# A linear-attention block with 64 routed experts on one core: batches written out in a given order, the last two shared-expert batches inside the experts' steps, logits as a three-pass product

## The chip, the core and the metric

The kernel runs on one core of a Trainium2 chip. The metric is device time in microseconds of one execution. The engines are named as in the profile: PE (TensorE, matmuls; PEld its weight loads), DVE (VectorE), ACT (ScalarE), POOL (GpSimd) and SP (SyncE, which here only issues transfers). PEclk is the granted clock of TensorE, 1.00 being 2.4 GHz and 0.50 being 1.2 GHz.

## The reference

The input x has 8 batches of 512 tokens with D = 256 features. Two blocks follow each other, each a normed residual. Cut to what is computed:

```python
# attention: 16 heads of 16 features, linear (no softmax)
q = relu(x @ Wq) / 4;  k = relu(x @ Wk) / 4;  v = x @ Wv;  u = silu(x @ Wu)
kv = einsum('bhlk,bhlv->bhkv', k, v)
out = einsum('bhlk,bhkv->bhlv', q, kv)
out = srms_norm(out) * u;   return out @ Wo
# experts: 64, the 6 highest of each token, at most 128 tokens (slots) an expert
scores = softmax(xf @ gate_w.T);  gate_vals, idx = top_k(scores, 6)
pos = (running count of the expert's tokens) - 1;  keep = pos < 128
h = silu(xe @ w1) * (xe @ w3);  ye = h @ w2            # xe: the tokens of an expert's slots
routed = sum over a token's 6 choices of gate_val * ye[expert, pos] * keep
z = silu(xf @ sw1.T) * (xf @ sw3.T) @ sw2.T            # the shared expert, 352 wide
return routed + z
# the whole
x = x + layernorm(attention(layernorm(x)))
x = x + layernorm(experts(layernorm(x)))
```

## The kernel before, in words

Each engine has its own program, and a stage waits on counting semaphores for its operands and for the buffers that it writes. Every queue runs in its order, so what stands behind a waiting instruction waits too. The residual `resid` of all eight batches stays in SBUF.

**Attention loop.** `steps(engine, body)` calls `body(i)`: the first three iterations (`PEEL`) and the last three are written out, those between run in a `Fori` loop. Iteration i works at once on batch i (queries, keys and values, gates, block products `kv`), i-1 (the heads' outputs, their norm, the output product, the first residual) and i-2 (normed rows, logits, choice, shared expert, table of slots); `live`, `ending` and `deferred` say what is left out or moved in the first and last iterations. After iteration B-1 the iterations B and B+1 drain the last batch, and the last batch's down step of the shared expert stands in the experts' steps. Matmuls on f32 data are made in three passes of fp32r, high and low parts apart (`product`, lines 1123 to 1130): 

```python
nc.tensor.matmul(out_, ah, bh, start=first, stop=False)
nc.tensor.matmul(out_, ah, bl, start=False, stop=False)
last = nc.tensor.matmul(out_, al, bh, start=False, stop=last_)
```

ScalarE makes the high parts (line 505), VectorE the low parts (`lo_part`, line 759) and GpSimd the low parts of the shared expert's hidden rows (line 389). PE's transposes stand at line 1136, its heads' outputs at line 1254. The logits (line 1217) are eight f32 matmuls per batch from an f32 copy of the transposed rows, written straight as tokens by experts. GpSimd adds the residual at line 437; VectorE multiplies the heads' outputs by the gates at line 898 and takes the root of the head norms at lines 829 to 831. The start of VectorE's queue has the statistics of batch 0 (line 782), then the low parts of the first four weights.

**Choice and table.** Per batch VectorE takes the 8 highest scores of a token (MAX8), marks the six chosen (`sel`), PE counts positions with matmuls on a triangular matrix (line 1326), and for all 64 experts the position is cut into a low part (3 bits) and a high part. `onehots` compares both against counters, for each of four tiles (lines 935 and 936), multiplies by the token's number (line 940), and 32 matmuls add up the table `table`, tile by tile (`queue_table`). Behind the last table, `slot_operands`, 16 small matmuls (line 1399) and `index` give `gather_rows` and `scatter_rows`, the row numbers for the experts.

**Experts.** 64 steps: GpSimd gathers an expert's 128 rows (line 454) and scatter-adds its results into two sums in device memory (line 462, `sums[e % 2]`); SP loads weights into 8 rooms; PE makes four products per step:

```python
if e + 1 < E:
    tokens_T(e + 1)              # line 1412
if e < E:
    expert_up(e)                 # line 1422
if e == 0:
    down(B - 1)                  # the last batch's shared expert
if 1 <= e <= E:
    hidden_T(e - 1)              # line 1430
if e >= 2:
    expert_down(e - 2)           # line 1440
```

The PSUM banks of each product alternate by `e % 2`. The shared expert's results of every batch are written as rows into `sums[0]` (so they are added there by the scatters), and `sums[1]` is filled with zeros; the first scatter waits for all eight.

**Final norm.** In 16 parts of two tiles: SP loads both sums, VectorE adds them (line 1097), takes statistics, and adds the residual; ScalarE scales, SP stores.

The kernel is one function of some 1,400 lines; the lines that matter are quoted here and in the diff.

## Time and profile before

| what | value |
|---|---|
| time, median of 3 runs (lowest, highest) | 622.56 us (620.82, 622.78) |
| time of the profiled execution | 625.61 us |
| its span, first to last instruction | 623.7 us |
| mean granted clock | 0.916 |
| PE busy | 483.5 us (78%), PEld 390.8 (63%) |
| DVE, ACT, POOL busy | 322.2 (52%), 307.3 (49%), 312.2 (50%) |
| transfers | 88.13 MB, mean 141 GB/s |

The stages by their marks in the timeline: a full batch of the loop lasts from one group of heads' outputs (141.99) to the next (179.64); the loop's last residual starts at 282.52; the first gather of an expert is issued at 349.25, the first scatter at 367.38 and the last at 568.63; the rest is the final norm. The views used below are the page with the shares, the busy time of every engine in a stretch (windows), the instructions of an engine in order of time (timeline; consecutive like instructions are one row with their count, and the brackets tell how long the engine stood idle before and who released it) and the groups by line. Matmuls overlap, so the distance between two starts tells more than the sum of durations.

### The profile page before, as it was taken

The numbers are of one execution on the slowest core, as the hardware profiler recorded it, in microseconds if no ns is written. First come the engines' busy times: TensorE is split into PE (matmuls) and PEld (weight loads), VectorE is DVE, ScalarE is ACT, GpSimd is POOL, SyncE is SP. The second block draws the span as 40 slices with busy tenths as digits, with TensorE's granted clock in tenths as the row PEclk, the third lists the DMA queues.
The fourth block names the chain that finished last, engine by engine and source line by source line (L and its number), as shares of the span: only waits on it lengthen the run. The fifth ranks groups of instructions, "written<-read, shape, count | busy, mean of one in ns | idle before, by whom it ended". The sixth has DMA issues, their size and how long they took to land. (4 is left out here: it accounts for less than half of the span.)

```text
span 623.7 us, 9784 instructions
## 1 busy us (share of the span) xinstructions
PE 483.5 (78%) x2976; PEld 390.8 (63%) x2976; DVE 322.2 (52%) x963; ACT 307.3 (49%) x674; POOL 312.2 (50%) x295
## 2 busy tenths in 40 slices
PE   2998999999999999994778498987788878892000
PEld 1787788898988889893666375655556556661000
DVE  5254788897888988769698110111011011010895
ACT  5555658647566674643642143444343444441343
POOL 4122333342432334224340548778777778784586
PEclk9999999999999999996979598999998899897555
DMA  9910010101001010006104469999999999977794
GB/s 298 372 45 1 1 44 34 44 35 42 0 34 42 34 42 34 15 29 177 44 2 142 122 182 253 275 255 263 266 245 236 250 271 260 252 161 143 233 314 162
DMA packets 60857, 88.13 MB, mean 141 GB/s; under 512 B 5426, under 2 KB 44308, under 8 KB 60820
## 3 DMA queue, kind: packets, MB, share of 16 engines
q1 hardware_dynamic: 48532, 68.79, 34.5%
q0 software_dynamic: 12288, 18.88, 15.2%
q8 instruction: 18, 0.29, 0.2%
q14 instruction: 19, 0.16, 0.1%
HBM read 61.18 MB, written 26.48 MB: 141 GB/s over the span
## 5 line engine op out<-in xcount | busy, mean ns | idle before, releaser
L1084 DVE TENSOR_TENSOR work<-work,bank 128x176 f32<-128x176 f32 x64 | 21.6, 338 | 192.1 <-ACT work L715 192.1
L462 POOL DMA_INDIRECT sums<-work,scatter_rows x64 | 101.5, 1586 | 34.7 <-issue 12.6
L369 POOL TENSOR_TENSOR small<-small,neg_half 128x4 f32<-128x4 f32 (+1 forms) x40 | 42.3, 1057 | 105.2 <-DVE small L788 89.8
L1422 PE MATMUL bank<-work 128*128 128x352 f32 x256 | 92.6, 487 | 0.0
L454 POOL DMA_INDIRECT work<-token_rows,gather_rows x64 | 63.2, 987 | 28.2 <-issue 27.3
L389 POOL TENSOR_TENSOR hT_lo<-work,hT_hi 128x512 fp32r<-128x512 f32 (+1 forms) x24 | 31.7, 1326 | 80.2 <-ACT hT_hi L505 80.2
L1440 PE MATMUL bank<-work 88*128 88x256 f32 x256 | 67.2, 386 | 0.0
L1412 PE MATMUL bank<-ident,work 128*128 128x128 f32 x128 | 27.9, 301 | 38.9 <-DMA work<-token_rows,gather_rows 38.8
L1422 PEld LDWEIGHTS bank<-work 128*128 128x128 f32 x256 | 46.3, 201 | 15.0 <-issue 2.5
L1412 PEld LDWEIGHTS bank<-ident,work 128*128 128x128 f32 x128 | 15.7, 147 | 55.3 <-DMA work<-token_rows,gather_rows 44.8
L1136 PE MATMUL bank<-ident,work 128*128 128x128 f32 x192 | 27.6, 295 | 25.5 <-ACT work L519 17.0
L1440 PEld LDWEIGHTS bank<-work 88*128 88x128 f32 x256 | 44.6, 195 | 3.9 <-issue 0.2
L715 ACT ACTIVATE work<-bank 128x176 f32<-128x176 f32 x64 | 20.3, 318 | 53.1 <-PE bank L1422 53.1
L728 ACT ACTIVATE work<-bank,work 128x256 f32<-128x256 f32 x64 | 30.4, 474 | 32.3 <-PE bank L1440 31.8
L1127 PE MATMUL bank<-w_hi,xT_hi 128*128 128x256 f32 (+1 forms) x128 | 44.3, 346 | 0.6 <-ACT work L589 0.6
L1128 PE MATMUL bank<-w_lo,xT_hi 128*128 128x256 f32 (+1 forms) x128 | 43.1, 337 | 0.0
L1129 PE MATMUL bank<-w_hi,xT_lo 128*128 128x256 f32 (+1 forms) x128 | 42.9, 335 | 0.0
L709 ACT ACTIVATE work<-bank 128x256 f32<-128x256 f32 x64 | 24.3, 380 | 34.9 <-PE bank L1412 34.9
L1136 PEld LDWEIGHTS bank<-ident,work 128*128 128x128 f32 x192 | 22.9, 152 | 29.1 <-issue 12.4
L1127 PE MATMUL bank<-x2T_hi,s_hi 128*128 128x512 f32 (+1 forms) x96 | 39.9, 416 | 0.7 <-ACT work L547 0.7
L1128 PE MATMUL bank<-x2T_lo,s_hi 128*128 128x512 f32 (+1 forms) x96 | 38.7, 403 | 0.0
L1129 PE MATMUL bank<-x2T_hi,s_lo 128*128 128x512 f32 (+1 forms) x96 | 38.5, 401 | 0.0
(153 smaller groups left out, 1257.5 us busy)
## 6 DMA issues: line engine op xcount, KB each, us to landing
work<-w SPq DMA_DIRECT2D x64, 352.0 KB, 4.9
work<-w SPq DMA_DIRECT2D x64, 192.0 KB, 5.1
work<-sums SPq DMA_DIRECT2D x32, 256.0 KB, 4.1
token_rows<-work SPq DMA_DIRECT2D x8, 640.0 KB, 3.2
sums<-work SPq DMA_DIRECT2D x1, 4224.0 KB, 17.4
resid<-x SPq DMA_DIRECT2D x8, 512.0 KB, 8.8
sums<-work SPq DMA_DIRECT2D x8, 512.0 KB, 2.9
result<-work SPq DMA_DIRECT2D x16, 256.0 KB, 2.9
```

The costliest lines, as they stand in the source:

```text
L369: pool.tensor_tensor(out_, in_, neg_half[:, 0:in_.shape[1]], ALU.pow).then_inc(S[done], 1)
L389: pool.tensor_tensor(hT_lo[0:w, j, :], hT[0:w, j, :], hT_hi[0:w, j, :].bitcast(F32), ALU.subtract).then_inc(S["pool_hT"], 1)
L454: pool.indirect_dma_start(out=xe[:, e % XS, :], out_offset=None, in_=rows, in_offset=bass.IndirectOffsetOnAxis(ap=gather_rows[:, e:e + 1], ...
L462: pool.indirect_dma_start(out=sums[e % NS], out_offset=bass.IndirectOffsetOnAxis(ap=scatter_rows[:, e:e + 1], axis=0), in_=ye[:, e % YS, : ...
L728: nc.scalar.activation(ye[:, e % YS], bank[6 + e % 2][:, 0:D], ACT.Copy, scale=xe[:, e % XS, D + e:D + e + 1]).then_inc(S["act_ye"], 1)
L1127: nc.tensor.matmul(out_, ah, bh, start=first, stop=False)
L1128: nc.tensor.matmul(out_, ah, bl, start=False, stop=False)
L1129: last = nc.tensor.matmul(out_, al, bh, start=False, stop=last_)
L1136: last = nc.tensor.transpose(bank[banks[c_]][:, tile_of(t)], src[:, t, c_ * P:(c_ + 1) * P], ident[:, :])
L1412: last = nc.tensor.transpose(bank[e % 2][:, c_ * P:(c_ + 1) * P], xe[:, e % XS, c_ * P:(c_ + 1) * P], ident[:, :])
L1422: last = nc.tensor.matmul(bank[2 + e % 2][:, 0:2 * F], xeT[:, e % 2, c_, :], w13_sb[slot][:, c_, :], start=(c_ == 0), stop=(c_ == K - 1))
L1440: last = nc.tensor.matmul(bank[6 + e % 2][:, 0:D], hidT[0:FH, e % 2, c_, :], w2_sb[slot][0:FH, c_, :], start=(c_ == 0), stop=(c_ == 1))
```

## The change

Batches, stages and numbers are the same; the order, the place of some buffers and three computations differ.

1. *Order.* `steps`, `Fori`, `live`, `ending` and `deferred` go. `iterations(body)` calls `body(i)` for i from -2 to B+6, all written out, and each engine's `body` lists small stage functions at lags of its own. The shared expert's up step stands at lag 6, its down step at 6 to 7 and its rows out later (before: both at lag 2). The transposed normed rows are kept for three batches (`RANKS`), those of batch 6 in the space of `xT`.
2. *The shared expert's last two batches* (6 and 7) are not in the iterations (`in_loop`: b < `SOON` = 6). Their products stand in the experts' steps (`late_step`): a half of an up product (three matmuls of 128x512) in every second step for 24 steps, then four down tiles (nine matmuls each) in four steps, for batch 6 from step 2 and for batch 7 from step 32. Their low parts are VectorE's instead of GpSimd's. The results stay in SBUF (`z_late`) and VectorE adds them in the final norm; `sums[0]` has zeros there. The experts' PSUM banks no longer alternate, except that of the up product.
3. *Logits* (`gate_product`): six matmuls 64x512 (two K halves, three passes), a copy by ScalarE and four transposes of PE, in place of eight f32 matmuls. VectorE makes the low part of the gate once.
4. *Choice.* PE adds 4096*(e+1) to every position, VectorE multiplies by `sel` and takes the 8 highest per token: six keys hold expert and position. Two comparisons follow, of 24 choices with 128 positions and with 64 experts, and a product with the token's number. 24 matmuls give a table of slots by experts, and `slot_operands` and the 16 small matmuls go.
5. *Start, queues.* VectorE's queue has the statistics of batch 1 ahead of the low parts of the first weights. Expert weights are loaded earlier and one by one. The scatters start with `sums[1]`, and the wait for the shared rows stands ahead of the second.

The core of the diff:

```diff
-PEEL = 3
+SOON, HSTEPS, RANKS = 6, 30, 3
...
+        def in_loop(b):
+
+            return 0 <= b < SOON
+
+        def iterations(body):
+
+            for i in range(-2, B + 7):
                 body(i)
...
+        def late_step(e, b):
+            return e - 2 - HSTEPS * (b - SOON)
...
@@ SP
+            sp.dma_start(sums[0][1 + SOON * L:ACC_ROWS, :].rearrange("(p r) d -> p r d", p=P),
+                         zeros.rearrange("p (o d) -> p o d", o=1).to_broadcast([P, (N + P - SOON * L) // P, D])).then_inc(S["dma_zero0"], 16)
...
@@ GpSimd, experts
+                j = (e + 1) % NS
...
                 if e == 2:
-
+                    pool.wait_ge(S["dma_zero1"], 16)
+                if e == 3:
                     pool.wait_ge(S["dma_zero0"], 16)
-                    pool.wait_ge(S["dma_zero1"], 16)
-                    pool.wait_ge(S["dma_z"], 16 * B)
+                    pool.wait_ge(S["dma_z"], 16 * SOON)
...
@@ DVE
+            def choices(b):
+
+                wait_apart(dve, ("dve_keys", b + 1))
+                for t in range(T):
+                    last = nc.vector.max(key8[:, t, :], keys[:, t, :])
...
+                matches(onehot_e[:, :, :], e_h[:, :, :], iota_e[:, :]).then_inc(S["dve_expert"], 1)
...
+                matches(onehot_pos[:, :, :], pos_h[:, :, :], iota_pos[:, :]).then_inc(S["dve_onehot"], 1)
...
+                nc.vector.tensor_tensor(by_tile, by_tile, code_b, ALU.mult).then_inc(S["dve_onehot"], 1)
...
+                    if b >= SOON:
+                        add.then_inc(S["dve_const"], 1)
+                        dve.wait_ge(S["dve_const"], 2 + n - SOON * T // CT)
+                        dve.wait_ge(S["act_z"], 2 * b + 2)
+                        add = nc.vector.tensor_tensor(total[:, room], total[:, room], z_late[:, b - SOON, h:h + CT], ALU.add)
...
@@ PE, logits and table
-                            last = nc.tensor.matmul(bank[gate_bank][:, t * E:(t + 1) * E], x2T[:, k, tile_of(t)], gate[:, k, :], start=(k == 0), stop=(k == K - 1))
+                last = product(bank[3][0:E, :], [(parts(gate_hi, gate_lo, ALL, k, ALL), parts(hi, lo, ALL, k, ALL)) for k in range(K)])
...
+                    last = nc.tensor.transpose(bank[2][:, t * E:(t + 1) * E], gate_cols[0:E, tile_of(t)], ident[0:E, 0:E])
...
+                for j in range(J):
+                    last = nc.tensor.matmul(bank[6][:, 0:E], onehot_pos[:, j, :], onehot_e[:, j, :], start=(j == 0), stop=(j == J - 1))
...
@@ PE, experts' steps
-                if e == 0:
-
-                    down(B - 1)
-                if e == 1:
-                    pe.wait_ge(S["act_z"], 2 * B)
+                for b in range(SOON, B):
+                    at_ = late_step(e, b)
+                    for t in range(T):
+                        if at_ == 27 + t:
+                            late_down(b, t)
+                    if at_ % 2 == 0 and 0 <= at_ < 24:
+                        n = at_ // 2
+                        h_up(b, n // 4, n // 2 % 2, (n % 2,))
```

PE's queue in the experts' steps, from the transposes of expert 3 on, one row for each pair of like matmuls (`tokens_T`, `expert_up`, `hidden_T`, `expert_down`). Before:

```order
L1412 MATMUL bank<-ident,work 128x128 [waits act_xeT,dma_xe3]
L1422 MATMUL bank<-work 128x352 [waits dve_hid,act_xeT,dma_w13_2]
L1430 MATMUL bank<-ident,work 88x128 [waits dve_hid]
L1440 MATMUL bank<-work 128x256 [waits act_hidT,dma_w2_0]
L1412 MATMUL bank<-ident,work 128x128 [waits act_xeT,dma_xe4]
L1422 MATMUL bank<-work 128x352 [waits dve_hid,act_xeT,dma_w13_3]
L1430 MATMUL bank<-ident,work 88x128 [waits act_hidT,dve_hid]
L1440 MATMUL bank<-work 128x256 [waits act_hidT,dma_w2_1]
```

Now, the same place; `xT_hi`, `xT_lo` hold the transposed rows of batch 6, and `s_hi`, `s_lo` the shared expert's weights:

```order
L1502 MATMUL bank<-ident,work 128x128 [waits act_xeT,dma_xe3]
L1512 MATMUL bank<-work 128x352 [waits dve_hid,act_xeT,dma_w13_2]
L1129 MATMUL bank<-xT_hi,s_hi 128x512 [waits act_z]
L1130 MATMUL bank<-xT_lo,s_hi 128x512
L1131 MATMUL bank<-xT_hi,s_lo 128x512
L1520 MATMUL bank<-ident,late 88x128 [waits act_hidT,dve_hid]
L1532 MATMUL bank<-work 128x256 [waits act_z,act_hidT,dma_w2_0]
L1502 MATMUL bank<-ident,work 128x128 [waits act_xeT,dma_xe4]
L1512 MATMUL bank<-work 128x352 [waits dve_hid,act_xeT,dma_w13_3]
L1520 MATMUL bank<-ident,late 88x128 [waits act_hidT,dve_hid]
L1532 MATMUL bank<-work 128x256 [waits act_ye,act_hidT,dma_w2_1]
```

In this step the three products of 128x512 stand between the expert's up product and the transposes of the hidden rows, behind a wait for ScalarE's copy of the last down step of the iterations (`act_z`); the next step has none.

DVE's queue for the last batch, from the positions to the addition of its table. Before (lines 935 and 936 come four times in all, once per tile, and line 940 too):

```order
L1029 TENSOR_TENSOR posi<-bank,work 128x256 [waits pe_pos]
L1032 TENSOR_REDUCE small<-sel 128x64
L1034 TENSOR_TENSOR taken<-taken,small 128x64 [waits dve_pos,dve_link]
L1052 TENSOR_SCALAR lo_i<-posi 128x256
L1053 TENSOR_SCALAR hi_i<-posi 128x256
L1054 CAST lo_h<-lo_i 128x256 [waits dve_link]
L1055 CAST hi_h<-hi_i 128x256
L935 TENSOR_TENSOR onehot_lo<-lo_h,iota_lo 128x512 [waits pe_table,dve_link]
L936 TENSOR_TENSOR onehot_hi<-hi_h,iota_hi 128x1024
L940 TENSOR_SCALAR onehot_lo<-onehot_lo,token_code 128x512 [waits dve_link]
L928 TENSOR_TENSOR work<-work,bank 128x512 [waits act_hT,pool_hT,act_tu]
L877 TENSOR_TENSOR table<-table,bank 128x512 [waits pe_table]
```

Now:

```order
L926 TENSOR_TENSOR work<-bank,sel 128x256 [waits pe_pos]
L938 MAX key<-work 128x8 [waits dve_keys,pool_const]
L940 CAST key_i<-key 128x24 [waits dve_link,pool_const]
L941 TENSOR_SCALAR pos_i<-key_i 128x24 [waits dve_link]
L942 TENSOR_SCALAR e_i<-key_i 128x24
L943 CAST pos_h<-pos_i 128x48 [waits dve_link]
L948 TENSOR_TENSOR onehot_pos<-pos_h,iota_pos 128x3072 [waits pe_table,dve_link]
L931 TENSOR_REDUCE small<-sel 128x64 [waits pe_pos]
L932 TENSOR_TENSOR taken<-taken,small 128x64 [waits dve_link]
L948 TENSOR_TENSOR onehot_e<-e_h,iota_e 128x1536 [waits pe_table]
L969 TENSOR_TENSOR onehot_e<-onehot_e,token_code 128x1536 [waits dve_expert]
L973 TENSOR_TENSOR table<-table,bank 128x64 [waits pe_table]
```

The cutting of 256 positions and the eight comparisons became four MAX8 on keys, work on 24 choices, and three passes over 3072, 1536 and 1536 numbers; the addition to the table is one of 64 columns instead of 512.

## Rows read from the trace of the kernel before

**Rows 1.** Windows by stage; columns: us from:to, length, PE, PEld, DVE, ACT, POOL busy (count), clock, DMA share, GB/s.
```profile
141.99:179.64 37.65, 36.46 (x274) 32.47 (x275) 31.89 (x95) 23.69 (x48) 13.52 (x12) 1.00 0.09 31
...
282.52:349.25 66.73, 43.82 (x329) 37.04 (x328) 55.21 (x151) 27.06 (x46) 19.97 (x18) 0.81 0.35 103
...
367.38:568.63 201.25, 166.89 (x735) 114.37 (x732) 20.60 (x61) 86.38 (x245) 156.22 (x121) 0.96 0.94 243
```

**Rows 2.** Timeline of PE in one full batch; columns: start, length (us), engine, line, operation.
```profile
145.84 1.97 PE L1217 MATMUL bank<-gate,work 128*128 128x64 f32 x16 [0.32 <-DVE x2T_lo L759]
...
149.13 0.40 PE L1127 MATMUL bank<-x2T_hi,s_hi 128*128 128x512 f32 x1
...
154.70 0.20 PE L1326 MATMUL bank<-sel,before 128*128 128x64 bf16 x1
...
164.24 0.36 PE L1127 MATMUL bank<-s_hi,hT_hi 128*128 128x256 f32 x1
...
168.64 1.95 PE L1254 MATMUL bank<-work 128*128 128x128 f32 x16
```

**Rows 3.** Timeline of PE in the drain.
```profile
289.49 1.97 PE L1136 MATMUL bank<-ident,work 128*128 128x128 f32 x8 [6.97 <-DVE work L898]
...
342.70 2.21 PE L1399 MATMUL bank<-own,work 128*128 128x8 f32 x16 [1.39 <-DVE work L1007]
```

**Rows 4.** Window in the drain, PE alone: length, busy (count), clock, DMA share, GB/s.
```profile
288.00:292.00 4.00, 1.97 (x8) 0.50 1.02 284
```

**Rows 5.** Timeline of the experts' steps, PE and POOL.
```profile
356.89 0.55 PE L1127 MATMUL bank<-s_hi,hT_hi 128*128 128x256 f32 x1
...
361.73 0.38 PE L1412 MATMUL bank<-ident,work 128*128 128x128 f32 x2
...
365.84 0.38 PE L1412 MATMUL bank<-ident,work 128*128 128x128 f32 x2
...
368.33 0.38 PE L1412 MATMUL bank<-ident,work 128*128 128x128 f32 x2
...
426.23 1.59 POOL L462 DMA_INDIRECT sums<-work,scatter_rows  x1 [0.30 <-issue]
```

**Rows 6.** Window in the final norm; columns as in Rows 1.
```profile
604.00:608.00 4.00, 0.00 (x0) 0.00 (x0) 3.93 (x14) 2.15 (x4) 3.41 (x5) 0.50 0.99 322
```

**Rows 7.** Timeline of the start and of the second batch's queries: SP, DVE, PE.
```profile
3.89 0.47 SPq L259 DMA_DIRECT2D resid<-x  x1
...
7.05 1.88 DVE L759 TENSOR_TENSOR w_lo<-work,w_hi 128x512 fp32r<-128x512 f32 x3
...
13.85 1.40 DVE L782 BATCH_NORM_STATS2 small<-resid 128x6 f32<-128x256 f32 x4
...
14.04 0.77 PE L1127 MATMUL bank<-xT_hi,w_hi 128*128 128x512 f32 x1 [1.46 <-ACT xT_hi L505]
...
34.31 0.47 PE L1127 MATMUL bank<-xT_hi,w_hi 128*128 128x512 f32 x1
```

**Rows 8.** Source line 259, the second batch's input: issue to landing.
```profile
DMA to landing us min/median/max: 6.4/6.4/6.4
```

**Rows 9.** Groups by line of DVE: line, operation, count | busy us, mean ns | idle before.
```profile
L936 DVE TENSOR_TENSOR onehot_hi<-hi_h,iota_hi 128x1024 f16<-128x1024 f16 x32 | 27.4, 855 | 0.0
...
L935 DVE TENSOR_TENSOR onehot_lo<-lo_h,iota_lo 128x512 f16<-128x512 f16 x32 | 18.8, 586 | 0.1
...
L1097 DVE TENSOR_TENSOR work<-work 128x512 f32<-128x512 f32 x16 | 10.9, 678 | 16.4 <-DMA work<-sums 16.4
...
L898 DVE TENSOR_TENSOR work<-work 128x1024 f32<-128x1024 f32 x8 | 9.8, 1222 | 0.0
```

**Rows 10.** Timeline of DVE and POOL at the end of the loop.
```profile
282.32 0.22 DVE L831 SCALAR_TENSOR_TENSOR small<-small 128x64 f32<-128x64 f32 x1
...
282.52 2.48 POOL L437 TENSOR_TENSOR resid<-resid,work 128x512 f32<-128x512 f32 x2 [1.13 <-ACT work L519]
...
282.58 1.28 DVE L829 SCALAR_TENSOR_TENSOR small<-small 128x64 f32<-128x64 f32 x1
```

More of the change, by code:

```diff
@@ L124, in build @@
         a = Carve(work)
[L125 to L127 removed]
+        k_sb, v_sb, xn, u_sb = (a.take(T, D) for _ in range(4))
         q_sb = a.take(K, L)
@@ L1080, in hidden_rows @@
+            iterations(body)
+            index()
             def hidden_rows(e):
@@ new lines, in rows_ready, with queries @@
+            def rows_ready(b):
+                pe.wait_ge(S["act_xT"], 2 * b + 2)
+                pe.wait_ge(S["dve_xT"], 2 * b + 2)
+            def queries(b, c_):
+                rows_ready(b)
+                if b == 0 and c_ == 0:
+                    pe.wait_ge(S["dve_w"], 1)
+                if c_ == 0:
+                    if b >= 4:
+                        pe.wait_ge(S["dve_logit"], b - 3)
+                    else:
+                        pe.wait_ge(S["dve_xT"], 2 * b + 1)
+                if c_ == 1:
+                    pe.wait_ge(S["dve_xT"], 2 * b + 2)
+                last = product(bank[2 + c_][:, :], [(parts(w_hi, w_lo, ALL, k, slice(c_ * P, (c_ + 1) * P)), parts(xT_hi, xT_lo, ALL, k, ALL)) for k in range(K)])
+                last.then_inc(S["pe_q"], 1)
@@ new lines, in gates @@
+            def gates(b, h):
+                if h == 0:
+                    rows_ready(b)
+                if b == 0 and h == 0:
+                    pe.wait_ge(S["dve_w"], 4)
+                if h == 0:
+                    pe.wait_ge(S["act_kv"], 4 * b + 3)
+                if h == 1:
+                    pe.wait_ge(S["act_kv"], 4 * b + 4)
+                for t in (2 * h, 2 * h + 1):
+                    last = product(bank[h][:, (t % 2) * D:(t % 2 + 1) * D],
+                                   [(parts(xT_hi, xT_lo, ALL, k, tile_of(t)), parts(w_hi, w_lo, ALL, k, slice(3 * D, 4 * D))) for k in range(K)])
+                last.then_inc(S["pe_u"], 1)
```

1661 lines of the change are left out of this document (854 added, 807 removed).

## The prediction

> **What bounds the kernel now.** I read the busy time by stage first [rows 1]: a full batch of the attention loop, the drain of the last batch up to the first gather, and the experts' steps from the first scatter to the last. The reader is to see in each which engine is nearly always busy, then in the order of time what that engine waits for.
>
> In a full batch TensorE is the bound: 36.46 us of 37.65 are busy at full clock, while VectorE has 31.89 and ScalarE 23.69 [rows 1]. Nothing but less matmul work shortens that stage. What the pieces cost is read from starts, since matmul records overlap [rows 2]: 24 products of the shared expert's up step go from 149.13 to 154.70, so 0.232 us each, and its down step from 164.24 to 168.64, 4.40 us. A batch's shared expert has 36 up products, 8.4 us, so it costs 12.8 us of TensorE, and the rest of a batch 36.46 - 12.8 = 23.7 us.
>
> The drain, from 282.52 to the first gather at 349.25, holds 43.8 us of TensorE work in 66.7 us [rows 1]: the engine stands 6.97 us for the last batch's gated output [rows 3], and behind that stop it runs at the lower level, granted clock 0.50 [rows 4], where eight transposes take 1.97 us [rows 3].
>
> In the experts' steps GpSimd is the bound: 63 scatters take 201.25 us, 3.19 us each [rows 1], one of them standing only 0.30 us, while TensorE needs 2.49 us for an expert (365.84 to 368.33) [rows 5]. TensorE's slack is 0.70 us an expert, 45 us in all.
>
> In the final norm VectorE is saturated: 3.93 us busy of 4.00 [rows 6].
>
> **The change, part by part.** The sum goes against the profiled execution's own span, 623.7 us (its time is 625.61, 3.05 above the median of three runs, 622.56, which has the same work); I apply the difference to the median.
>
> *Start.* In the new order VectorE takes the statistics of the second batch ahead of the low parts of the weights. That batch's input is issued at 3.89 and lands 6.4 us later, at 10.3 [rows 7, 8]; then come 2.1 us of statistics (1.40 for the four records, the rest an estimate), four low parts at 0.63 (1.88 for three) and two more of the inputs. The first product moves from 14.04 [rows 7] to about 16.6: +2.5. No row has this order, so the bounds are 0 and the 4.6 us of the moved work.
>
> *Attention.* Logits: 16 passes in 1.97 us [rows 2] become six products of 0.232 and four transposes of at most 0.5 us in all (half of the 1.97 for eight at the lower clock would be 1.0, half that at the full one): no change. The table goes from 32 to 24 small matmuls, and positions gain four: under 0.3 us, nothing. Eight batches at 23.7 plus six shared experts at 12.8 make 266 us of TensorE, where before it was 8 x 36.46 less the last down step, 287 us.
>
> To this come waits. (a) The first products run at the lower clock, about 2.5 us, as before. (b) The shared expert starts only at the seventh written-out iteration, so iterations 1 to 5 hold 16 to 24 us of TensorE work, and VectorE's queue can be longer: a full batch has 31.89 us of it now [rows 1]. Its comparisons cost 0.586 and 0.855 us for 512 and 1024 numbers [rows 9], so 0.53 ns per number and 0.32 fixed; the new three passes (3072, 1536, 1536 numbers) come to 4.2 us by that, and to 7.3 us at the 1222 ns for 1024 of the f32 row [rows 9], against 5.8 us for the eight comparisons now. I take the 16-bit row, as the new operands are 16-bit with runs of two. VectorE without the shared expert's products then has about 28 us against TensorE's 24 in iterations 4 and 5; with 1 to 2 us lost in each of iterations 1 to 3, I charge 12 us. The bounds are 0 (VectorE hidden) and 30 (five iterations at 30 us). (c) Two full iterations lose 1.2 us each, as now. (d) In the drain TensorE has work to put beside the last batch's chain (two and two thirds up steps, three down steps, three batches of routing, one output product: 51 us, where the chain took 59.8 us from 289.49 to 349.25 [rows 1, 3]). What stays bare is the selection (3 to 4 us, after the last logits, since the positions stand ahead of the last down step) and the one-hots (4 to 5); with small gaps I charge 12, bounds 4 and 24. (e) From the last table product to the first gather 4.6 us: now it is 4.3 from the end of the last small product (342.70 + 2.21) to 349.25 [rows 1, 3], and one addition comes before the index.
>
> First gather: 16.6 + 2.5 + 265 + 12 + 2.4 + 12 + 4.6 = 315, against 349.25: **-34**.
>
> By the Trainium skill, VectorE: DVE Perf Modes, "The perf-mode tier table", a tensor-tensor operation on 16-bit operands of unit step runs two elements a cycle at 0.96 GHz; by that the three passes take 3.2 us plus their fixed part, an estimate from the page, and the rows' 0.53 ns per number agree. If the operand that repeats along its middle axis did not qualify, the upper bound above would hold.
>
> *Start of the experts.* The down step of the last batch, 356.89 to 361.73 [rows 5], stands now between the first gather at 349.25 and the first scatter at 367.38 [rows 1], 18.1 us apart, and the first scatter waited for it through the writing of its rows. It leaves, and one 0.7 us product group enters: **-4**.
>
> *Experts' steps.* Two batches of shared work, 25.6 us, go under 45 us of slack. A step with three up products takes 2.49 + 0.70 = 3.19 us, just GpSimd's pitch; one with a down tile 3.59, eight times 0.4 over it: **+3**. The other bounds are 0 and all of the 25.6. The single PSUM banks cost nothing while a copy (0.4 us) ends before the next step's use. To the 201.25 us of [rows 1] I add no other.
>
> *Final norm.* Two batches come from SBUF, so VectorE does four more additions of 678 ns [rows 9] with a wait on itself each, on a saturated engine [rows 6]: **+3** (bounds 2.4 and 3.5). The larger zero fill, 1 MB more, lies beside the first batches: its first reader comes at the seventh iteration, so it costs nothing unless that reader were early.
>
> Sum: -34 - 4 + 3 + 3 = -32: span 591.7, and for the median 622.56 - 32 = **590.5 us**.
>
> **Rivals.** *TensorE stays full.* If the written-out order covers the ramp and the drain, 16 of the 24 us of waits go: 575. For it: the drain has 51 us of matmuls to spread. Against it: iterations 1 to 5 have little to cover with.
>
> *VectorE becomes the bound of the thin iterations.* At 30 us in iterations 3 to 6 and a slower drain, 17 us more: 608. For it: 31.89 us now. VectorE also slows while GpSimd works: one small operation takes 0.22 us and the next 1.28, as GpSimd's residual addition begins [rows 10]. By the Trainium skill, GPSIMD Engine Reference, "Key points", GpSimd shares its SBUF interfaces with VectorE and contends with instructions that have two SBUF inputs; the row agrees, and the new comparisons are long ones of that kind.
>
> *The experts' steps become TensorE's.* If stalls for weights and gathers leave no room, some 12 of the 25.6 us show: 602.
>
> *Slower than before: the order itself paces the iterations.* Every engine's queue is in order, so one late step (VectorE's gated output, behind the choice and the comparison of a batch three younger) holds the next iteration's transposes on TensorE. My sum has (247 - 37) / 7 = 30 us per iteration between the second batch's queries (34.31 [rows 7] and 2.5 later) and the last output transposes. At 34.6 us the gain is gone; at the present pitch of 37.65 the kernel takes 590.5 + 7 x 7.65 = 644. Against it: VectorE's whole work is below 32 us, so it would have to stand 3 us or more in each.
>
> **How the numbers follow.** My forecast 0.55; TensorE full 0.13; VectorE bound 0.15; the experts' steps 0.07; paced by the order 0.10. The first four are all faster by far more than 0.3%, about what a measurement of this kernel can tell from no change. The range reaches half way into the two large neighbours, and over the bounds of the ramp and the drain: 575 to 609. Faster 0.90, same 0.02 (a pace near 34.6), slower 0.08.
>
> **What would show it.** The first gather at 308 to 322; the first product near 16.6; full iterations still near 37 us, thin ones 24 to 30, where idle TensorE waits for VectorE's low parts; no stop of TensorE over 5 us before the first gather; scatters still every 3.19 us with the last some 201 to 206 us after the first; some 58 us from the last scatter to the end. A first gather past 340, or scatters more than 3.4 us apart on average, would make the prediction wrong, as would a second stop for the first products.

## The result, and the profile after

The changed kernel takes 596.5 us (median of 4 runs, 593.5 to 597.37), the kernel before 622.67 us (4 runs): a ratio of 0.9551, 95% interval 0.9516 to 0.9587. A ratio leaves out executions more than 1.5% above the fastest of their kernel. The forecast was 590.5 us, its range 575 to 609. The profiled execution has a span of 595.6 us against 623.7, so 28.1 us less; the medians differ by 26.2.

The stages, by the same marks in both traces (us):

| mark | before | after | change of the stage | forecast |
|---|---|---|---|---|
| first product of TensorE | 14.04 | 17.45 | +3.4 | +2.5 |
| first gather | 349.25 | 317.79 | -31.5 in all | -34 in all |
| first gather to first scatter | 18.13 | 14.47 | -3.7 | -4 |
| first to last scatter | 201.25 | 205.05 | +3.8 | +3 |
| last scatter to the end | 55.07 | 58.29 | +3.2 | +3 |

The busy shares on the page of after:

```profile
PE 478.9 (80%) x2880; PEld 382.5 (64%) x2880; DVE 305.3 (51%) x924; ACT 309.2 (52%) x675; POOL 292.9 (49%) x288
```

Windows of after, columns as in [rows 1]: two thin iterations (one batch's heads' outputs to the next), one that holds a shared expert in full, the stretch from the first product to the first gather, the experts' steps, the final norm.

```profile
95.06:124.83 29.77, 26.18 (x195) 21.91 (x193) 28.12 (x86) 20.00 (x41) 9.50 (x9) 0.94 0.07 24
124.83:154.67 29.84, 29.84 (x222) 25.86 (x219) 27.78 (x92) 21.02 (x43) 8.17 (x9) 1.00 0.07 23
154.67:191.59 36.92, 36.92 (x271) 32.19 (x267) 26.78 (x81) 23.98 (x48) 11.10 (x11) 1.00 0.10 33
...
17.45:317.79 300.34, 282.09 (x1960) 241.02 (x1960) 227.62 (x690) 181.59 (x354) 89.69 (x86) 0.97 0.20 67
...
332.26:537.31 205.05, 184.36 (x876) 132.84 (x874) 27.86 (x73) 95.92 (x261) 156.35 (x120) 0.99 0.92 238
...
537.31:595.60 58.29, 0.00 (x0) 0.00 (x0) 41.09 (x132) 17.47 (x32) 33.77 (x49) 0.51 0.70 221
```

The thin iterations (those that hold no full shared expert) are shared by TensorE and VectorE: VectorE is busy 28.12 us of 29.77 in the first of them, 27.78 of 29.84 in the second, where TensorE is busy throughout. The full iteration is TensorE's as before (36.92 us), but with 26.78 us of VectorE instead of the 31.89 of [rows 1]. The experts' steps now have 184.36 us of TensorE under GpSimd's pitch (the distance from one scatter to the next), where [rows 1] has 166.89. In the final norm VectorE does 41.09 us instead of 37.68.

The stretch from the first product to the first gather is 34.87 us shorter than before, where its row was:

```profile
14.04:349.25 335.21, 300.49 (x2164) 264.12 (x2164) 256.39 (x753) 190.58 (x372) 105.64 (x95) 0.96 0.19 62
```

TensorE's busy time in it fell by 18.4 us (300.49 to 282.09) and its idle time by 16.5 (34.72 to 18.25).

TensorE's timeline in after, the two places where it stood longest before the first gather (columns as in [rows 2]; the bracket is the idle time before, and who ended it):

```profile
17.45 0.77 PE L1129 MATMUL bank<-xT_hi,w_hi 128*128 128x512 f32 x1 [4.22 <-DVE xT_lo L787]
...
249.91 1.12 PE L1137 MATMUL bank<-ident,work 128*128 128x128 f32 x4 [4.48 <-DVE work L875]
250.68 0.78 PE L1129 MATMUL bank<-x2T_hi,s_hi 128*128 128x512 f32 x1
```

The first product waits 4.22 us for VectorE, which takes the second batch's statistics first. In the drain the stop is 4.48 us, for the same gated output as in [rows 3] (there 6.97); behind it TensorE is again at the lower level, a 128x512 product at 0.78 us.

### The profile page after: what moved, and what is told of

It reads as the page before. It is cut to its first block and busy times, and to the rows that moved or that the text cites. A ratio compares the mean times of both kernels' runs of the same rounds, so it can differ in the third digit from the quotient of the medians.

```text
span 595.6 us, 9233 instructions
## 1 busy us (share of the span) xinstructions
PE 478.9 (80%) x2880; PEld 382.5 (64%) x2880; DVE 305.3 (51%) x924; ACT 309.2 (52%) x675; POOL 292.9 (49%) x288
## 5 line engine op out<-in xcount | busy, mean ns | idle before, releaser
L458 POOL DMA_INDIRECT sums<-late,scatter_rows x64 | 101.4, 1584 | 37.1 <-ACT late L738 14.4
L1064 DVE TENSOR_TENSOR late<-late,bank 128x176 f32<-128x176 f32 x64 | 21.6, 338 | 185.3 <-ACT late L725 185.3
L376 POOL TENSOR_TENSOR small<-small,neg_half 128x4 f32<-128x4 f32 (+1 forms) x40 | 36.0, 900 | 151.1 <-DVE small L799 112.7
L1512 PE MATMUL bank<-work 128*128 128x352 f32 x256 | 89.3, 473 | 0.0
L725 ACT ACTIVATE late<-bank 128x176 f32<-128x176 f32 x64 | 20.3, 318 | 49.0 <-PE bank L1512 49.0
L1137 PE MATMUL bank<-ident,work 128*128 128x128 f32 x192 | 29.2, 289 | 20.4 <-ACT work L508 11.3
L412 POOL TENSOR_TENSOR hT_lo<-hT,hT_hi 128x512 fp32r<-128x512 f32 (+1 forms) x18 | 23.9, 1327 | 42.9 <-ACT hT_hi L499 42.9
L738 ACT ACTIVATE late<-bank,work 128x256 f32<-128x256 f32 x64 | 30.3, 474 | 25.6 <-PE bank L1532 24.5
L404 POOL TENSOR_TENSOR resid<-resid,work 128x512 f32<-128x512 f32 x16 | 24.3, 1524 | 31.4 <-ACT work L508 31.2
L1129 PE MATMUL bank<-x2T_hi,s_hi 128*128 128x512 f32 (+1 forms) x84 | 37.7, 449 | 2.1 <-ACT tu L633 1.1
L719 ACT ACTIVATE work<-bank 128x256 f32<-128x256 f32 x64 | 24.3, 379 | 24.7 <-PE bank L1502 24.4
L508 ACT ACTIVATE work<-work,small 128x256 f32<-128x256 f32 x32 | 17.5, 593 | 37.0 <-POOL small L378 37.0
```

Source lines behind the costliest of these rows:

```text
L376: pool.tensor_tensor(r, ve, neg_half[:, 0:ve.shape[1]], ALU.pow).then_inc(S[root], 1)
L404: pool.tensor_tensor(resid[:, b, two], resid[:, b, two], y_sb[:, two], ALU.add).then_inc(S["pool_x1"], 1)
L458: pool.indirect_dma_start(out=sums[j], out_offset=bass.IndirectOffsetOnAxis(ap=scatter_rows[:, e:e + 1], axis=0), in_=ye[:, e % YS, :], in ...
L738: nc.scalar.activation(ye[:, e % YS], bank[4][:, 0:D], ACT.Copy, scale=xe[:, e % XS, D + e:D + e + 1]).then_inc(S["act_ye"], 1)
L1137: last = nc.tensor.transpose(bank[bank_][:, tile_of(t)], src[:, t, c_ * P:(c_ + 1) * P], ident[:, :])
L1512: last = nc.tensor.matmul(bank[2 + e % 2][:, 0:2 * F], xeT[:, e % 2, c_, :], w13_sb[slot][:, c_, :], start=(c_ == 0), stop=(c_ == K - 1))
```

## The experiments

Every kernel below is the changed one with one edit, unless it says otherwise. Ratios are to the kernel before, with their 95% interval, as it ran beside each group of experiments (medians 622.35 us for runs 1 to 4, 622.85 for 5 to 8, 624.65 for 9 to 11); the changed kernel has 0.9551 [0.9516, 0.9587].

**Run 1: no shared expert in the experts' steps.** The loops over batches 6 and 7 in PE's, ACT's and DVE's steps are empty, and so are the additions in the final norm.

```diff
-                for b in range(SOON, B):
+                for b in ():
                     at_ = late_step(e, b)
...
-                    if b >= SOON:
+                    if b >= B:
                         add.then_inc(S["dve_const"], 1)
```

> The changed kernel without any shared-expert work in the experts' steps and without its four additions in the final norm: the shared expert of batches 6 and 7 is left out altogether. Theory: the 25.6 us of products that were put there cost only what they push past GpSimd's pitch. Then first to last scatter falls from 205.1 to 201 to 202 us (before the change 201.3), the final norm from 58.3 to 55 us, the first gather stays at 318 and the whole span is 588 to 590. Rival 1: the slower pitch comes from the single PSUM banks of the experts; then first to last scatter stays at 204 to 206 and the span is near 592. Rival 2: products in the steps cost far more than seen, hidden by other gains; then first to last scatter falls below 198.

585.98 us, 0.9437 [0.939, 0.9484]. First gather 317.1, final norm 55.0 as the theory had it; but first to last scatter took 195.9 us, which is the second rival's case:

```profile
330.90:526.80 195.90, 164.00 (x735) 111.83 (x733) 20.63 (x61) 86.78 (x245) 156.12 (x121) 0.98 0.95 249
```

So the work in the steps cost 9 us there, not 3 to 4. The bare pitch is 3.18 us; what comes on top in the kernel before (201.25) is mostly GpSimd waiting for an earlier scatter to land, 12.4 us in all against 6.5 us here and 8.0 in the changed kernel, and this varies from one profiled execution to the next. The forecast's +3 was measured against a "before" that carried such waits.

**Run 2: all eight batches in the iterations.** The in-loop limit goes from 6 to 8, the waits on PSUM banks for batches 6 and 7 follow, the row numbers are computed right after the last table, and the first gathers stand ahead of the last low parts on GpSimd.

```diff
-SOON, HSTEPS, RANKS = 6, 30, 3
+SOON, HSTEPS, RANKS = 8, 30, 3
...
                 if valid(i - 5):
                     add_table(i - 5)
+                if i - 5 == B - 1:
+                    index()
```

> The changed kernel with all eight batches of the shared expert in the written-out iterations (none in the experts' steps), the row numbers computed right after the last table and the first gathers issued ahead of the last low parts, as in the kernel before. Theory: TensorE has 25.6 us more to do before the experts' first products and the drain can hide 3 to 8 us of that in its idle 12 us. First scatter at 350 to 356 instead of 332.3, first to last scatter 201 to 202, final norm 55, span 606 to 613: a loss of 11 to 17 us, so this move is over a third of the whole gain. Rival: the drain has holes enough, and the move bought nothing; first scatter at 340 or earlier, span below 600.

603.0 us, 0.9717 [0.9654, 0.978], span 600.7. First scatter at 347.6, 15.3 us later than in the changed kernel, first to last 198.4, final norm 54.7. The theory is nearly right on the place of the first scatter (it said 350 to 356) and wrong on the balance: of the 15.3 us, 6.6 come back in the steps and 3.6 in the final norm. The move of two batches is worth 6.5 us of medians, a quarter of the gain (5.1 us of the profiled spans; by the ratios, whose intervals are wide, some 10). Where the rest comes from, TensorE's windows from the first product to the first scatter show, before:

```profile
14.04:367.40 353.36, 314.70 (x2236) 274.82 (x2237) 257.41 (x756) 195.69 (x385) 115.07 (x104) 0.95 0.20 63
```

and in this run:

```profile
16.49:347.60 331.11, 313.08 (x2139) 266.44 (x2140) 232.82 (x699) 194.30 (x381) 105.22 (x100) 0.98 0.20 65
```

TensorE is busy as long (314.70 and 313.08 us), and has 22.2 us less time to do it in: it stands 18.0 us instead of 38.7. Three quarters of the gain are idle time that went.

**Run 3: the gated output ahead of the choice on VectorE.**

```diff
+                if valid(i - 1):
+                    output(i - 1)
                 if valid(i - 4):
                     slot_keys(i - 4)
                     choices(i - 4)
                     onehot_slot(i - 4)
-                if valid(i - 1):
-                    output(i - 1)
```

> One move in VectorE's queue: the product of the heads' outputs with the gates stands ahead of the choice, its keys and the comparison of positions of the batch three older, instead of behind them. Theory: the two stops of TensorE for that product (2.28 us at 117 and 4.48 us at 249.9) shrink to under 1.5 us together, and with them the lower clock behind them (some 3 us); first gather at 309 to 313 instead of 317.8, span 587 to 591. Rival: what is pushed back is needed as soon (keys, comparison, table), and other stops of the same size appear in the next iterations; first gather at 316 to 319, span 594 to 597.

595.52 us, 0.9568 [0.9532, 0.9603]; first gather 318.3. The rival holds. TensorE's timeline:

```profile
118.77 0.41 PE L1129 MATMUL bank<-x2T_hi,gate_hi 128*64 128x512 f32 x1 [3.37 <-DVE x2T_lo L787]
...
247.16 0.66 PE L1137 MATMUL bank<-ident,work 128*128 128x128 f32 x4 [1.12 <-DVE work L875]
...
253.45 0.66 PE L1129 MATMUL bank<-x2T_hi,gate_hi 128*64 128x512 f32 x1 [3.81 <-issue]
```

The stop for the output falls from 4.48 to 1.12 us, and the next one, 3.81 us, ends 6.3 us behind it: VectorE makes the low part of the next normed rows behind the comparison that was pushed back. In the other iteration it is 3.37 us for the same operand.

**Run 4: the second batch's statistics behind the low parts at the start.**

```diff
+                if i == 0:
+                    row_stats(1)
-                if valid(i + 2):
+                if valid(i + 2) and i != -1:
                     row_stats(i + 2)
```

> One move in VectorE's queue at the start: the statistics of the second batch stand behind the low parts of the first four weights and of the first batch's rows, as before the change. Theory: the first product comes at 14 us instead of 17.45 and all of the attention follows; first gather 3 us earlier (314 to 315.5), span 592 to 593. Rival: the second batch's rows are late by as much and TensorE stops for them at its queries (37 us); first gather within 1 us of 317.8, span 595 to 596.

591.61 us, 0.9516 [0.9463, 0.9569]; the intervals overlap, but the first gather comes at 313.2, against 317.1 to 318.3 in the changed kernel and runs 1 and 3. The start of TensorE's timeline:

```profile
15.54 0.76 PE L1131 MATMUL bank<-xT_hi,w_hi 128*128 128x512 f32 x1 [1.46 <-DVE xT_lo L787]
...
17.81 0.63 PE L1133 MATMUL bank<-xT_hi,w_lo 128*128 128x512 f32 x1
18.23 0.45 PE L1131 MATMUL bank<-w_hi,xT_hi 128*128 128x512 f32 x1
```

The stop is 1.46 us, as in [rows 7], so 2.8 us of it are won. Behind it 6 products are 0.43 us apart (from 18.23 on they are 0.23 apart), in the changed kernel 13, which is 1.4 us more; but this number doesn't go with the stop: it is 7 to 14 in the six other traces with the long stop (runs 1, 2, 3, 5, 7 and 11), and with the short one 9 in runs 6 and 8 and 14 in the kernel before. So part of the earlier gather is this execution's luck.

**Run 5: the logits as eight f32 matmuls.**

```diff
-                for t in range(T):
-                    last = nc.tensor.transpose(bank[2][:, t * E:(t + 1) * E], gate_cols[0:E, tile_of(t)], ident[0:E, 0:E])
+                for t in range(T):
+                    for k in range(K):
+                        last = nc.tensor.matmul(bank[2][:, t * E:(t + 1) * E], x2[:, k, tile_of(t)], gate[:, k, :], start=(k == 0), stop=(k == K - 1))
```

> The changed kernel with the logits as eight f32 matmuls straight onto tokens by experts, as before the change, without the copy by ScalarE and the four transposes; they read the high part of the rows alone, so the low part is left out of the logits. Theory: 1.97 us against 1.4 + 0.5 us of TensorE are the same, and the three-pass form is no part of the gain; first gather within 1.5 us of 317.5, span 593 to 597. Rival: the shorter product is worth its 0.5 us and more in each batch; first gather later by 3 us or more, span over 598.

599.29 us, 0.9578 [0.9517, 0.9639]. The four runs lie between 591.24 and 600.51 us and the interval overlaps that of the changed kernel, so the times decide nothing. The profiled execution, the longest of the four, is the rival's case (first gather 321.3, span 598.8), but not by 0.5 us in each batch: its two full iterations together take 73.2 us against 73.0 in the changed kernel, and the other 3 us arise in the three iterations before them (85.8 us against 82.8). A gain of up to 3.5 us by the new form stays possible.

**Run 6: in iterations 4 and 8, output and low parts of the rows ahead of the choice; with the start order of run 4.**

```diff
+                if i in AHEAD_AT:
+                    output(i - 1)
+                    gate_rows_lo(i - 3, 0)
+                    gate_rows_lo(i - 3, 1)
                 if valid(i - 4):
                     slot_keys(i - 4)
...
```

> On top of the start order of the fourth run: in the two iterations in which TensorE stopped for the gated output (the fifth and the last with queries of its own), VectorE takes the gated output and both low parts of the next normed rows ahead of keys, choices and comparison. Theory: TensorE stops for what its own next products read, and VectorE's order alone decides it; the stops (2.3 and 4.5 us, or 3.4, 1.1 and 3.8 us when only the output went ahead) shrink to under 2.5 us together and the lower clock behind them goes; first gather at 306 to 310 (313.2 with the start order alone), span 582 to 587. Rival: VectorE is saturated there, with every order some operand is 4 us late; first gather at 312 or later, span over 588.

590.1 us, 0.9448 [0.9401, 0.9496]; first gather 313.3, as in run 4. The rival again. Who TensorE waited for, from 14 us to 320 (total us, times, longest):

```profile
PE bank L1136 <- DVE work L842: 3.4, 1, 3.4
...
PE bank L1350 <- DVE onehot_e L970: 1.9, 1, 1.9
...
PE bank L1144 <- DVE work L876: 1.1, 1, 1.1
```

Output and rows are in time; now the masked block product (line 842) is 3.4 us late, and the distance between the heads' outputs of that iteration grows from 29.5 (run 4) to 31.4 us.

**Run 7: the comparisons without runs of two.** The repeated operand is read with a step of zero along the innermost axis.

```diff
-                                               numbers.rearrange("p j (o q) -> p j o q", o=1).to_broadcast([P, J, n, 2]),
+                                               numbers[:, :, 0:1].to_broadcast([P, J, n]),
```

> The changed kernel with the same comparisons and the same product, their repeated operand read by a step of zero along the innermost axis instead of in runs of two. Theory: these passes lose the rate of 0.53 ns per number and fall to about that of f32 (1222 ns for 1024), so 3.7 us a batch become about 7; VectorE, which bounds the thin iterations and the last batch's chain, passes on 3.5 us at the end and some 3 us in one or two iterations: first gather at 322 to 328, span 600 to 606. Rival: only the last batch's passes show, first gather at 320 to 321.5. Second rival: the step of zero costs nothing, all as in the changed kernel.

607.18 us, 0.9747 [0.9707, 0.9787]; first gather 330.4, so the theory holds and its size was too small (it said 322 to 328). VectorE's groups in the changed kernel (columns as in [rows 9]):

```profile
L948 DVE TENSOR_TENSOR onehot_pos<-pos_h,iota_pos 128x3072 f16<-128x3072 f16 x8 | 14.1, 1759 | 0.3
...
L969 DVE TENSOR_TENSOR onehot_e<-onehot_e,token_code 128x1536 f16<-128x1536 f16 x8 | 9.6, 1202 | 0.3
...
L948 DVE TENSOR_TENSOR onehot_e<-e_h,iota_e 128x1536 f16<-128x1536 f16 x8 | 7.6, 949 | 0.0
```

and in this run:

```profile
L948 DVE TENSOR_TENSOR onehot_pos<-pos_h,iota_pos 128x3072 f16<-128x3072 f16 x8 | 26.9, 3358 | 0.3
...
L948 DVE TENSOR_TENSOR onehot_e<-e_h,iota_e 128x1536 f16<-128x1536 f16 x8 | 15.4, 1923 | 0.0
...
L969 DVE TENSOR_TENSOR onehot_e<-onehot_e,token_code 128x1536 f16<-128x1536 f16 x8 | 14.1, 1758 | 0.3
```

3.1 us more of VectorE per batch make the two thin iterations 32.9 us each (29.8 before) and the first gather 12.6 us later. A microsecond of VectorE in every batch is worth some 4 us of the first gather and 3.4 us of the whole.

**Run 8: the last batch's chain ahead of the shared expert's steps, on top of run 6.** On PE, and alike on ACT and DVE, the iterations from 11 on (on DVE from within 10) become one list; the last batch's normed rows get a buffer of their own and PSUM banks 0 and 1.

```diff
+                gate_rows_T(b, 0)
+                gate_rows_T(b, 1)
+                h_up(5, 0, 0)
...
+                queue_table(b)
+                h_down(5, 0)
+                h_down(5, 1)
...
```

> On top of the drain order: the last batch's chain (transposes of its normed rows, logits, choice, table) goes ahead of the shared expert's steps of batches 4 and 5 on all engines, its normed rows have a buffer and two PSUM banks of their own, and the last down step stands behind the last table. Theory: in the drain TensorE's shared work is filler, and only the order of the chain sets the first gather; it comes some 8 us earlier than with the drain order alone: 298 to 303, span 575 to 580, faster than both kernels. Rival: VectorE's own work (choice of two batches, hidden rows) fills the drain and the gather comes at most 3 us earlier: 304 or later, span over 580.

585.94 us, 0.9404 [0.9372, 0.9435], span 585.0: faster than both kernels, but by the rival: first gather 310.4, 2.9 us earlier than run 6, and first gather to first scatter 13.0.

**Run 9: as run 8, with VectorE's other order in iteration 8 alone** (`AHEAD_AT = (8,)`).

> The last-chain kernel, with VectorE's other order in one iteration only (the last with queries of its own), not in the fifth, where it made the distance between two groups of heads' outputs 31.4 us instead of 29.5. Theory: in the fifth iteration VectorE is full, and what goes ahead there makes something else late (the masked block product, 3.4 us); undone, that iteration takes 29.5 us again and everything behind comes 2 us earlier: first gather at 307.5 to 309 (310.4), span 582 to 584 (585.0). Rival: the drain's chain takes the 2 us back; span 584.5 to 586.

584.31 us, 0.9384 [0.9338, 0.9431]. The fifth iteration is back at 29.75 us. The profiled execution began 1.2 us later (first product 15.47, run 8 14.23) and had its first gather at 310.2; its scatters took 206.0 us, so its span of 588.1 is no measure of this edit. The medians differ by 1.6 us in the direction of the theory, within their intervals. Run 10 is the same up to the first gather; it began at 14.10 and had the gather at 308.9, in the theory's range.

**Run 10: as run 9, with the late work spread.** 

```diff
-SOON, HSTEPS, RANKS = 6, 30, 3
+SOON, HSTEPS, RANKS = 6, 28, 3
...
-                        if at_ == 27 + t:
+                        if at_ == 27 + 2 * t:
...
-                        if at_ == 29 + 2 * h:
+                        if at_ == 30 + 4 * h:
```

> As the run before, with the down tiles of the late shared expert in every second step, between the steps that hold up products, and batch 7 two steps earlier, so that no step holds two pieces. Theory: the steps over GpSimd's pitch are those with a down tile (3.53 to 3.57 us instead of 3.18, and 4.26 where an up product stands in the same step); first to last scatter 200 to 201.5 instead of 202.7 to 205, span 2 us below the run before. Rival: the steps over the pitch come from transfers that land late; first to last scatter stays at 202 to 205.

583.01 us, 0.9343 [0.9304, 0.9382]; first to last scatter:

```profile
322.00:522.70 200.70, 182.65 (x876) 131.96 (x874) 27.82 (x73) 96.05 (x261) 157.33 (x121) 1.00 0.93 243
```

200.7 us with 182.65 us of TensorE in it, in the theory's range, against 202.7 and 206.0 in runs 8 and 9. That number alone shows little: the unspread work took 200.3 us in run 11, and GpSimd's waits for an earlier scatter to land, which change from one execution to the next, fell by 4.3 us against run 9 (8.3 to 4.0). What the spread itself did is seen in the waits for ScalarE's results behind TensorE: 5.2 us between the first and the last scatter, against 8.8 in run 9 and 8.7 in the changed kernel, and no step with two pieces. The intervals of runs 8 to 10 overlap; this is the lowest median: 2.3% below the changed kernel (583.01 to 596.5), 6.6% below the kernel before.

**Run 11: the comparisons made more than once in the changed kernel.**

```diff
+                link(matches(onehot_e[:, :, :], e_h[:, :, :], iota_e[:, :]))
                 matches(onehot_e[:, :, :], e_h[:, :, :], iota_e[:, :]).then_inc(S["dve_expert"], 1)
...
+                link(matches(onehot_pos[:, :, :], pos_h[:, :, :], iota_pos[:, :]))
+                link(matches(onehot_pos[:, :, :], pos_h[:, :, :], iota_pos[:, :]))
                 matches(onehot_pos[:, :, :], pos_h[:, :, :], iota_pos[:, :]).then_inc(S["dve_onehot"], 1)
```

> The changed kernel with VectorE's comparisons made more than once: the one with the positions three times, the one with the experts twice, 4.5 us more of VectorE per batch (a full iteration had 31.9 us of VectorE before the change and has 25.0 to 26.8 now). Theory: VectorE's lighter choice is what lets the written-out order gain; at the rate of the run without runs of two (3.1 us more a batch, first gather 12.6 us later) the first gather comes 17 to 20 us later, at 335 to 338, span 612 to 617: nearly all that the kernel gained with its shared expert kept in the iterations (23 us of span) is gone. Rival: the order gains by itself; first gather at 328 or earlier, span under 607.

616.9 us, 0.9892 [0.9859, 0.9925]; first gather 339.1, the theory's case. Who TensorE waited for, from 14 us to 338:

```profile
PE bank L1140 <- DVE work L875: 16.9, 3, 7.9
...
PE bank L1346 <- DVE onehot_e L972: 3.9, 1, 3.9
```

With 4.5 us more of VectorE per batch, the first gather is 21.3 us later, and 20.4 of the 26.2 us that the change had gained are gone (by the medians; three quarters by the ratios). The old choice itself was not tried in the new order, nor the new choice in the old order; a full iteration had 31.89 us of VectorE and has 26.78 now, 5.1 us less, which is more than this run put back.

## Why the prediction was right, and where its steps were not

**The sum.** All five stages came out on the forecast's side, none more than 2.5 us off; the forecast difference was -32, the profiled one -28.1. The time missed by 6.0 us: 3.9 of it are these stages, the rest that the profiled execution of before was 3.05 us above its median and that of after only 0.87.

**First product, +2.5.** Right in kind: the first product stands at 17.45 in this execution, at 17.6 in run 5, and at 16.3 to 16.5 in five others with the same start (runs 1, 2, 3, 7 and 11), where 16.6 was forecast.

**First gather.** Right in its total by luck: two errors cancel. From the first product I had 267.5 us of work (2.5 and 265, though its own parts add up to 266.4) and 31 us of waits and chain; the row from 17.45 to 317.79 has 282.09 us busy and 18.3 idle. The work term was 14.6 us short: an iteration without shared work has about 24.2 us (29.84 less 24 products of 0.232 are 24.3), not 23.7, which makes 4 us in eight; and products at the lower level behind three stops (117, 250 and 306 us) were in no term, some 7 us by the windows with a clock under 1. The remaining 4 us I can't assign. The waits were too high: TensorE is idle for 6.0 us from the first product to 154.67 (12 in the forecast), not at all in the two full iterations (2.4), and for 12.3 from the last heads' outputs at 227.63 to the gather (12 and 4.6).

**Where the gain comes from.** This is the step that failed. The forecast had it as less TensorE work ahead of the experts (266 us instead of 287) and charged waits against it. Run 2 shows TensorE busy as long as before and 22 us less time. The written-out order with a lighter VectorE removes idle time; the two batches in the experts' steps add 5 to 10 us to that (6.5 by the medians). In the forecast's own terms the move was worth 21 + 4 - 3 - 3 = 19 us. How much of the rest is the order's and how much the lighter choice's stays open; run 11, where 5.8 us of the gain are left, suggests that the order needs the lighter VectorE.

**VectorE in the thin iterations.** "About 28 us against TensorE's 24 in iterations 4 and 5" is what the rows show for VectorE (28.12 and 27.78), but TensorE has 26.18 and 29.84: the second of them already holds 24 up products of the shared expert. Both take 29.8 us. I gave the case in which VectorE sets the time 0.15, at 608 us; it is neither the forecast nor that rival. VectorE is the busier engine in the first of these iterations, TensorE in the second; with 3.1 us more VectorE sets both (32.9 us, run 7), and TensorE's stops in the drain are for VectorE's operands (runs 3 and 6). At 29.8 us it costs less than I let it.

**The comparisons.** Forecast 4.2 us at the 16-bit rate; the three groups measure 1759, 949 and 1202 ns, 3.9 in all. By the Trainium skill, VectorE: DVE Perf Modes, "The perf-mode tier table", 16-bit tensor-tensor operations run two elements a cycle; the trace agrees, with 1759 ns for 3072 numbers in runs of two. With a step of zero innermost the same operation takes 3358 ns (run 7), 1.9 times as long.

**Logits, no change.** Not settled by run 5, whose one trace leans the other way by 3 us.

**Experts' steps, +3.** The mechanism is there, and the total of +3.8 is luck, since the 201.25 us of before held 12.4 us of waits for an earlier scatter and the changed kernel holds 8.0. Against runs 2 and 1 the work in the steps costs 6.6 and 9.1 us. GpSimd's timeline of after, behind the last four down tiles:

```profile
520.32 1.59 POOL L458 DMA_INDIRECT sums<-late,scatter_rows  x1 [0.69 <-issue]
523.88 1.57 POOL L458 DMA_INDIRECT sums<-late,scatter_rows  x1 [1.98 <-ACT late L738]
527.41 1.55 POOL L458 DMA_INDIRECT sums<-late,scatter_rows  x1 [1.96 <-ACT late L738]
530.98 1.55 POOL L458 DMA_INDIRECT sums<-late,scatter_rows  x1 [2.02 <-ACT late L738]
```

These scatters are 3.53 to 3.57 us apart, and the last three wait for ScalarE's weighting behind TensorE; 3.59 was forecast. But the forecast took GpSimd's pitch as 3.19 us in every step, and here it isn't: all 64 gathers have been issued, and the same scatters in run 1, without the late work, are 1.85 to 2.61 us apart:

```profile
514.18 1.59 POOL L458 DMA_INDIRECT sums<-late,scatter_rows  x1 [0.30 <-issue]
516.08 1.57 POOL L458 DMA_INDIRECT sums<-late,scatter_rows  x1 [0.30 <-issue]
518.69 1.55 POOL L458 DMA_INDIRECT sums<-late,scatter_rows  x1 [1.04 <-DMA sums<-late,scatter_rows]
520.54 1.55 POOL L458 DMA_INDIRECT sums<-late,scatter_rows  x1 [0.30 <-issue]
```

So the term that was mis-sized is the eight times 0.4 us. The last six distances sum to 17.0 us instead of 12.6, which is 4.4 of the 9.1 us; another 1.1 is the one step that holds a down tile and an up product (4.26 us); the rest are the other tiles, at most 0.4 us each as forecast, and scatters that landed later. Run 10 has no step with two pieces and one down tile fewer at the end, where its last six distances sum to 14.9 us.

**Final norm, +3.** 3.2, by other prices: the four additions take 1253 ns each, not 678 (below), so 5.0 us, and 1.6 us come back from line 1105 (16 operations of 425 ns on average, before 525), which takes 0.17 us behind such an addition and some 0.5 elsewhere.

**The rivals.** TensorE full: the drain had the matmuls but not the operands. The experts' steps: 6.6 to 9.1 of that rival's 12 us do show against runs 2 and 1, and not against the kernel before. Paced by the order, slower: no iteration took over 37 us.

## What to carry to other kernels

Before giving an engine's work away, see whether that engine was busy or waiting: here, with all work left in place, the bound engine was busy as long as before and its idle time went, and the lever was another engine's in-order queue, where a microsecond in each batch cost 3.4 to 4.6 of the whole (runs 7 and 11). In such a queue, moving one late operand forward made the next one late (runs 3 and 6). Work put under another engine's pitch is free only in steps whose own work and the added piece together stay below that pitch; the last steps, where the pitch can be shorter, have to be looked at by themselves, and the price is read from a run without the work, not from the stage before.

## What the runs showed of the hardware that I had not expected

Some operations of VectorE ended just behind one of GpSimd. DVE in the changed kernel:

```profile
110.07 0.18 DVE L941 TENSOR_SCALAR pos_i<-key_i 128x24 int32<-128x24 int32 x1
110.16 1.92 DVE L942 TENSOR_SCALAR e_i<-key_i 128x24 int32<-128x24 int32 x1
112.12 1.21 DVE L943 CAST pos_h<-pos_i 128x48 f16<-128x48 int32 x1
113.24 0.18 DVE L944 CAST e_h<-e_i 128x48 f16<-128x48 int32 x1
```

and POOL in the same stretch:

```profile
110.10 1.95 POOL L397 TENSOR_TENSOR work<-work,small 128x1024 f32<-128x1024 f32 x1
112.01 1.27 POOL L404 TENSOR_TENSOR resid<-resid,work 128x512 f32<-128x512 f32 x1
```

An operation on 24 numbers that takes 0.18 us takes 1.92, to 112.08, where GpSimd's ends at 112.05; the next takes 1.21, to 113.33, and GpSimd's next ends at 113.28. By the Trainium skill, SBUF — State Buffer, "SBUF: two separate sides", the two engines share a pair of ports under an exclusive lock, and whoever comes second is blocked, not slowed; the rows agree. The forecast had taken a row of this kind [rows 10] as a general slowing. It also explains the dearer additions of the final norm, DVE:

```profile
574.75 1.25 DVE L1096 TENSOR_TENSOR work<-work,late 128x512 f32<-128x512 f32 x1
```

and POOL:

```profile
574.73 0.73 POOL L493 TENSOR_TENSOR work<-resid,work 128x256 f32<-128x256 f32 x1
```

GpSimd's addition of the residual ends at 575.46, and the rest of VectorE's 1.25 us, 0.54, is 0.14 less than the 0.68 that such an addition takes by itself; the small operations above end 0.03 and 0.05 us behind GpSimd's, also some 0.14 less than their 0.18.

The same wait lengthened the gated output, the operand of TensorE's stops at 117 and 250 us. Four of its eight products took 2.28 to 2.30 us in the changed kernel, where before all eight took 1.21 to 1.23. DVE ahead of the longer stop:

```profile
245.89 1.76 DVE L948 TENSOR_TENSOR onehot_pos<-pos_h,iota_pos 128x3072 f16<-128x3072 f16 x1
247.57 2.28 DVE L875 TENSOR_TENSOR work<-work 128x1024 f32<-128x1024 f32 x1
```

and POOL:

```profile
247.05 1.72 POOL L404 TENSOR_TENSOR resid<-resid,work 128x512 f32<-128x512 f32 x1 [1.63 <-ACT work L508]
```

GpSimd's addition, 1.27 us by itself, begins during VectorE's comparison and ends 1.12 us behind it, at 248.77; the gated output ends 1.08 us behind that. So by these rows some 1.06 us of each of these stops are this wait; no run moved GpSimd's addition to show it.
